# Attention scores on the whole TensorE array, with the causal mask as operand rows, in place of two heads on two halves of the rows

## What was changed

The operand rows of one head now fill 127 rows of the array: rows 0 to 47 the split queries or keys, rows 48 and 49 the maximum (zero in the first pass), rows 50 to 61 the bias, rows 62 to 64 and 65 to 126 the mask. A diagonal block is one matmul with all 127 rows; the blocks off the diagonal are one matmul with rows 0 to 64, in which the three extra mask rows contribute nothing of weight. The separate mask matmuls are gone. The arrays q_aug and k_aug have one slot for each of 16 heads in place of 8; the loads of operand rows are one DMA for each of the two arrays and group in place of two, those of the maxima two in place of four. The mask rows are written once, at the start, for every head. Scores are emitted once in each step.

```diff
+MROW = NSPLIT
+BIAS = MROW + 2
+SINGLE = BIAS + NBIAS
+SINGLES = [P - 2, P - 4, P - 3]
+OFF_ROWS = SINGLE + len(SINGLES)
+PAIRS = (P - 4) // 2
+ROWS = OFF_ROWS + PAIRS
...
 def slot_of(g, h):
-    return 2 * g + h % 2
+    return G * g + h
...
+            def constant_rows(p):
+                sp.dma_start(q_aug[p][BIAS:SINGLE], aug_q).then_inc(aug_in[p], 16)
+                sp.dma_start(k_aug[p][MROW:SINGLE], aug_k).then_inc(aug_in[p], 16)
+                for aug, mask in ((q_aug, mask_q), (k_aug, mask_k)):
+                    sp.dma_start(aug[p][SINGLE:ROWS],
+                                 mask.rearrange("r (o t) -> r o t", o=1).to_broadcast([ROWS - SINGLE, H, T]))\
+                      .then_inc(aug_in[p], 16)
...
-                for aug, dram in ((q_aug, q_dram), (k_aug, k_dram)):
-                    for u in range(2):
-                        first = head_of(g, 2 * u)
-                        sp.dma_start(aug[p][HALF * u:HALF * u + NSPLIT, 2 * g:2 * g + 2],
-                                     dram[p][:, :, first:first + 3:2].rearrange("s d h t -> (s d) h t"))\
-                          .then_inc(aug_loaded[p][g], 16)
+                first = head_of(g, 0)
+                for aug, dram, rows in ((q_aug, q_dram, NSPLIT + 2), (k_aug, k_dram, NSPLIT)):
+                    sp.dma_start(aug[p][0:rows, G * g:G * (g + 1)], dram[p][:, first:first + 2 * G - 1:2])\
+                      .then_inc(aug_loaded[p][g], 16)
...
             # first pass
-                pe.matmul(s1_of(b, g, i)[:, col:col + cols], q_aug[p][row:row + NKEY, slot, q * P:(q + 1) * P],
-                          k_aug[p][row:row + NKEY, slot, 0:cols], start=(n == 0), stop=False)
-            def mask_first_pass(b, g, i):
-                h, q = P1_UNITS[i][0]
-                pe.matmul(diagonals(s1_of(b, g, i), P1_DIAGONALS[q]), mq_b[half_of(h):half_of(h) + HALF, :],
-                          mask_blocks(mk_b, h, P1_DIAGONALS[q]), start=False, stop=True).then_inc(s1_full, 1)
+                for h, q in P1_UNITS[i]:
+                    slot, queries = slot_of(ng, h), slice(q * P, (q + 1) * P)
+                    if q:
+                        pe.matmul(bank[:, col:col + q * P], q_aug[p][0:OFF_ROWS, slot, queries],
+                                  k_aug[p][0:OFF_ROWS, slot, 0:q * P], start=True, stop=True)
+                    col += q * P
+                    last = pe.matmul(bank[:, col:col + P], q_aug[p][0:ROWS, slot, queries],
+                                     k_aug[p][0:ROWS, slot, queries], start=True, stop=True)
+                    col += P
+                last.then_inc(s1_full, 1)
...
             # second pass
-                pe.matmul(s2_bank[i % 2][:, col:col + WIDTH[j]], k_aug[p][row:row + KROWS, slot, j * P:(j + 1) * P],
-                          q_aug[p][row:row + KROWS, slot, j * P:T], start=(n == 0), stop=False)
-            def mask_second_pass(i):
-                h, j = P2_UNITS[i][0]
-                pe.matmul(diagonals(s2_bank[i % 2], P2_DIAGONALS[j]), mk_b[half_of(h):half_of(h) + HALF, :],
-                          mask_blocks(mq_b, h, P2_DIAGONALS[j]), start=False, stop=True).then_inc(s2_full, 1)
+                for h, j in P2_UNITS[i]:
+                    slot, keys, w = slot_of(g, h), slice(j * P, (j + 1) * P), WIDTH[j] - P
+                    last = pe.matmul(bank[:, col:col + P], k_aug[p][0:ROWS, slot, keys],
+                                     q_aug[p][0:ROWS, slot, keys], start=True, stop=True)
+                    col += P
+                    if w:
+                        last = pe.matmul(bank[:, col:col + w], k_aug[p][0:OFF_ROWS, slot, keys],
+                                         q_aug[p][0:OFF_ROWS, slot, (j + 1) * P:T], start=True, stop=True)
+                    col += w
+                last.then_inc(s2_full, 1)
...
             def scores(b, g, k):
                 unit = unit_at(k) if live(NG * b + g + 1) else None
-                passes = [(*slot, i) for i in range(N2) for slot in due(SLOT_STEP["second pass"] + i, b, g, k)]
-                for n in range(2):
-                    if unit is not None:
-                        first_pass(b, g, unit, n)
-                    for slot in passes:
-                        second_pass(*slot, n)
                 if unit is not None:
-                    mask_first_pass(b, g, unit)
-                for *_, i in passes:
-                    mask_second_pass(i)
+                    first_pass(b, g, unit)
+                for i in range(N2):
+                    for slot in due(SLOT_STEP["second pass"] + i, b, g, k):
+                        second_pass(*slot, i)
...
             def iteration(b):
                 for at, s, g, k in slots(b):
-                    if k % 2 == 0:
-                        scores(b, g, k)
-                        scores(b, g, k + 1)
+                    scores(b, g, k)
```

More of the change, by code:

```diff
@@ L51 @@
 NBIAS = 12
-HALF = P // 2
 FAR = -1e30
@@ L56 @@
 PART_ROWS = {"q": [(0, 3, 5), (1, 4), (2,)], "k": [(0, 1, 2), (3, 4), (5,)]}
-NKEY = NSPLIT + NBIAS
-KROWS = NKEY + 2
-NSLOT = H // 2
+MROW = NSPLIT
[5 more added lines that the diff above has]
+ROWS = OFF_ROWS + PAIRS
 NP = NG // 2
@@ L74 @@
 J_ORDER = [0, 1, 3, 2]
-P1_DIAGONALS = {3: slice(3, 4), 1: slice(1, 4, 2), 0: slice(0, 4, 3)}
-P2_DIAGONALS = [slice(0, 1), slice(0, 4, 3), slice(0, 4, 2)]
 EXPS_OF = {0: 4, 1: 8, 3: 8, 2: 10}
@@ L95, in slot_of @@
 def slot_of(g, h):
-    return 2 * g + h % 2
-def half_of(h):
-    return HALF * (h // 2)
+    return G * g + h
 SLOT_STEP = {
@@ L231, with build @@
 }
-def build(nc, x, w_a, w_f, w_b, decay, ln_w, mu, b_cols, bo_row, ident, mask_q, mask_k, pos, aug_q, aug_k, out):
+def build(nc, x, w_a, w_f, w_b, decay, ln_w, mu, b_cols, bo_row, ident, mask_q, mask_k, pos, aug_q, aug_k, zero_rows, out):
     ctx = ExitStack()
@@ L254, in build @@
         id_f = sb("id_f", [P, P])
-        mq_b = sb("mq_b", [P, P], BF16)
-        mk_b = sb("mk_b", [P, P], BF16)
         w_table = sb("w_table", [P, T])
@@ L313, in build @@
         parts = {n: sb(f"{n}parts", [P, 3, T], BF16) for n in "qk"}
-        q_aug = [sb(f"q_aug{p}", [P, NSLOT, T], BF16) for p in range(2)]
-        k_aug = [sb(f"k_aug{p}", [P, NSLOT, T], BF16) for p in range(2)]
+        q_aug = [sb(f"q_aug{p}", [P, H, T], BF16) for p in range(2)]
+        k_aug = [sb(f"k_aug{p}", [P, H, T], BF16) for p in range(2)]
         v_aug = [sb(f"v_aug{p}", [P, NT, H, VW]) for p in range(2)]
-        q_dram = [nc.dram_tensor(f"q_dram{p}", [6, HD, H, T], BF16, kind="Internal").ap() for p in range(2)]
-        k_dram = [nc.dram_tensor(f"k_dram{p}", [6, HD, H, T], BF16, kind="Internal").ap() for p in range(2)]
+        q_dram = [nc.dram_tensor(f"q_dram{p}", [NSPLIT + 2, H, T], BF16, kind="Internal").ap() for p in range(2)]
+        k_dram = [nc.dram_tensor(f"k_dram{p}", [NSPLIT, H, T], BF16, kind="Internal").ap() for p in range(2)]
         bmax = [sb(f"bmax{p}", [P, G, 2, NT - 1]) for p in range(2)]
@@ L333, in build @@
         o_t = xr["ffn2"]
-        ident_in, table_in, cols_in, masks_in = (sem(n) for n in ("ident_in", "table_in", "cols_in", "masks_in"))
-        bw_in, weights_in, aug_in = sem("bw_in"), sem("weights_in"), sem("aug_in")
+        ident_in, table_in, cols_in, zeros_in = (sem(n) for n in ("ident_in", "table_in", "cols_in", "zeros_in"))
+        bw_in, weights_in = sem("bw_in"), sem("weights_in")
+        aug_in = [sem(f"aug_in{p}") for p in range(2)]
         fills, values_set = sem("fills"), [sem(f"values_set{p}") for p in range(2)]
@@ L534, in _ @@
             sp.dma_start(wb[:], w_b).then_inc(weights_in, 16)
-            sp.dma_start(mq_b[:], mask_q).then_inc(masks_in, 16)
-            sp.dma_start(mk_b[:], mask_k).then_inc(masks_in, 16)
             for p in range(2):
-                for u in range(2):
-                    sp.dma_start(q_aug[p][HALF * u + NSPLIT:HALF * u + NKEY], aug_q[u]).then_inc(aug_in, 16)
-                    sp.dma_start(k_aug[p][HALF * u + NSPLIT:HALF * u + KROWS], aug_k[u]).then_inc(aug_in, 16)
+                sp.dma_start(q_dram[p][NSPLIT:NSPLIT + 2], zero_rows).then_inc(zeros_in, 16)
+            def constant_rows(p):
[5 more added lines that the diff above has]
+                      .then_inc(aug_in[p], 16)
+            constant_rows(0)
+            constant_rows(1)
             def m_rows_in(s, g, b):
@@ L548, in m_rows_in @@
                 for r in range(2):
[L549 to L552, removed]
+                    sp.dma_start(dst[MROW + r:MROW + r + 1, G * g:G * (g + 1), :].rearrange("o h (i q) -> o (h i) q", q=P),
+                                 m_rows[p][r][:]).then_inc(m_loaded[p], 16)
             def parts_to_dram(b, n):
@@ L560, in parts_to_dram @@
                     for copy in PART_ROWS[n][i]:
-                        sp.dma_start(dram[copy].rearrange("d h t -> h d t"), parts[n][:, i, :])\
+                        sp.dma_start(dram[HD * copy:HD * (copy + 1)].rearrange("d h t -> h d t"), parts[n][:, i, :])\
```

(71 more changed lines are left out.)

## The program it belongs to

```python
x = x + _L0_attn_a_ref(_layernorm(x), ...)      # retention: four 128x128 products, a cumulative sum
x = x + _L0_ffn_ref(_layernorm(x), ...)
x = x + _L0_attn_b_ref(_layernorm(x), ...)      # below
x = x + _L0_ffn_ref(_layernorm(x), ...)

def _L0_attn_b_ref(x, Wq, bq, Wk, bk, Wv, bv, Wo, bo):
    ...
    scores = jnp.einsum('bhqd,bhkd->bhqk', q, k) * scale
    scores = scores + _alibi_bias_causal(l, scores.dtype)[None]   # -slope * |i - j|, -inf above the diagonal
    attn = jax.nn.softmax(scores, axis=-1)
    out = jnp.einsum('bhqk,bhkd->bhqd', attn, v)
    ...
```

## Baseline

| | |
|---|---|
| time, median of 3 runs | 490.99 us (489.7 to 494.55) |
| the profiled execution's own time | 495.21 us |
| its span | 493.4 us |
| mean granted TensorE clock | 0.95 |
| TensorE matmul busy | 443.3 us (90%) |
| TensorE weight load busy | 235.8 us (48%) |
| VectorE busy | 363.4 us (74%) |
| ScalarE busy | 269.0 us (55%) |
| GpSimd busy | 202.0 us (41%) |
| DMA traffic | 32.33 MB, 40657 packets |
| TensorE's longest waits between 100 and 400 us | 5.8 us for the maxima's rows by DMA, 2.9 us for VectorE in the retention |

### Its profile

How to read it: one execution, slowest core, us unless ns; L and a number is a source line. 1 busy time by engine, 2 the same in 40 slices (tenths; PEclk the granted TensorE clock), 3 DMA queues, 4 the chain that set the end, 5 groups by cost and what they waited for, 6 DMA issues and landing times. The chain is left out here.

```text
span 493.4 us, 10273 instructions
## 1 busy us (share of the span) xinstructions
PE 443.3 (90%) x3800; PEld 235.8 (48%) x3800; DVE 363.4 (74%) x877; ACT 269.0 (55%) x494; POOL 202.0 (41%) x312
## 2 busy tenths in 40 slices
PE   8768679879999999999999998899999999989884
PEld 7537443434354545454545444444545444434353
DVE  7636448769689968997799779885999769775123
ACT  3220404456675767477656765567466855755521
POOL 3132565222638173817472656275444404003020
PEclk9989979779999999899989999999899999998897
DMA  8100363410134014410431042104220350000000
GB/s 175 34 22 1 86 187 92 140 34 23 27 104 130 24 33 119 117 37 24 130 111 42 25 128 92 40 23 120 62 81 24 106 153 3 3 24 2 1 23 21
DMA packets 40657, 32.33 MB, mean 66 GB/s; under 512 B 6968, under 2 KB 40120, under 8 KB 40504
## 3 DMA queue, kind: packets, MB, share of 16 engines
q1 hardware_dynamic: 39888, 31.15, 23.0%
q10 hardware_dynamic: 720, 0.53, 0.5%
HBM read 16.72 MB, written 14.68 MB: 64 GB/s over the span
## 5 line engine op out<-in xcount | busy, mean ns | idle before, releaser
L786 ACT ACTIVATE pt<-s_bank 128x512 f32<-128x512 f32 x320 | 176.1, 597 | 105.8 <-PE s_bank L1303 103.2
L1297 PE MATMUL s_bank<-q_aug,k_aug 62*128 62x384 bf16 (+3 forms) x512 | 109.2, 308 | 13.7 <-DMA q_aug<-m_rows 7.7
L1266 PE MATMUL s_bank<-k_aug,q_aug 60*128 60x384 bf16 (+3 forms) x512 | 107.5, 308 | 5.0 <-DMA k_aug<-k_dram 2.9
L1010 DVE TENSOR_REDUCE bmax<-s_bank 128x4 f32<-128x512 f32 x128 | 81.1, 682 | 27.9 <-PE s_bank L1272 27.5
L1319 PE MATMUL o_bank<-pt,v_aug 128*32 128x512 f32 (+3 forms) x1024 | 94.4, 466 | 0.2 <-ACT pt L786 0.2
L1004 DVE TENSOR_REDUCE negm<-s_bank 128x1 f32<-128x512 f32 x128 | 82.0, 680 | 12.0 <-PE s_bank L1272 12.0
L1303 PE MATMUL s_bank<-mq_b,mk_b 64*128 64x256 bf16 (+1 forms) x320 | 75.2, 256 | 0.0
L1272 PE MATMUL s_bank<-mk_b,mq_b 64*128 64x256 bf16 (+1 forms) x320 | 72.6, 256 | 0.0
L1266 PEld LDWEIGHTS s_bank<-k_aug,q_aug 60*128 60x128 bf16 x512 | 34.8, 95 | 73.2 <-issue 21.9
L1297 PEld LDWEIGHTS s_bank<-q_aug,k_aug 62*128 62x128 bf16 x512 | 34.4, 95 | 47.5 <-ACT pt L786 28.9
L1006 DVE TENSOR_REDUCE negm<-s_bank 128x2 f32<-128x512 f32 x64 | 40.9, 679 | 15.9 <-PE s_bank L1272 15.9
(11 more groups left out here) (182 smaller groups left out, 726.2 us busy)
## 6 DMA issues: line engine op xcount, KB each, us to landing
q_dram<-qparts SPq DMA_DIRECT2D x48, 128.0 KB, 2.4
k_dram<-kparts SPq DMA_DIRECT2D x48, 128.0 KB, 2.4
q_aug<-q_dram SPq DMA_DIRECT2D x64, 96.0 KB, 2.4
k_aug<-k_dram SPq DMA_DIRECT2D x64, 96.0 KB, 2.5
x_in<-x SPq DMA_DIRECT2D x8, 256.0 KB, 3.0
q_aug<-m_rows SPq DMA_DIRECT2D x128, 2.0 KB
out<-dx_ffn SPq DMA_DIRECT2D x7, 256.0 KB, 2.3
k_aug<-aug_k SPq DMA_DIRECT2D x4, 112.0 KB
```

The lines of the kernel that those rows point to most:

```text
L786: act.activation(pt[s % 2][:, a:a + T], s2_bank[i % 2][:], ACT.Exp).then_inc(exp_done, 1)
L1010: dve.tensor_reduce(bmax[nxt][:, h].rearrange("p a c -> p (a c)")[:, 2:], bank[:].rearrange("p (j k) -> p j k", j=NT), AX.X, ALU.max).then ...
L1266: pe.matmul(s1_of(b, g, i)[:, col:col + cols], q_aug[p][row:row + NKEY, slot, q * P:(q + 1) * P], k_aug[p][row:row + NKEY, slot, 0:cols], ...
L1297: pe.matmul(s2_bank[i % 2][:, col:col + WIDTH[j]], k_aug[p][row:row + KROWS, slot, j * P:(j + 1) * P], q_aug[p][row:row + KROWS, slot, j * ...
```

## On the chip

Slower: a run takes 3.7% more time than it did.

The changed kernel took 511.11 us (median of 4 runs, 508.04 to 516.24), against 492.02 us for the kernel before in the same comparison. The ratio is 1.0366, with a 95% interval of 1.0314 to 1.0418: slower by 3.7%.

The account below looks back on a forecast made before the run. The prediction took TensorE to bound the kernel: 491 us, plus 43 for score columns, plus 8 for changes between score and float32 work, minus 6 from idle time, gave 536 us, range 522 to 552.

Parts of the forecast that it names:

- TensorE is the limit, and the kernel gains what its stream gains: Mid-run, TensorE busy 97.27 and 94.52 of 100 us bounds the kernel; whatever length its instruction stream gains, the kernel gains.
- 43 us for score columns that no longer run two heads side by side: Score matmuls: per group 3.1 us on two halves becomes 4.5 us in sequence; 32 x 1.35 = 43 us added.
- the one well-matched pair from which the forecast was taken: Two matmuls on opposite row halves starting together at 290.21, next pair 0.28 us later; read as 0.44 ns a column.
- 8 us more for changes between score work and float32 work: Single-step score sections add changes to and from float32 work, at 0.09 us each, costing 8 us.
- The 0.09 us at the end of a score section: Section from 290.21 to 290.86: 0.65 us less 2 x 0.28 for columns, taken as one change's price.
- three more in each group: Single-step sections were to add some three changes between score and float32 work per group, together 8 us.
- 6 us taken back by idle time: TensorE's 3 to 5 idle us of each 100 were to absorb perhaps 6 us of the added time.
- Nothing for the larger constant rows: Larger constant rows are loaded early, while the DMA is little used; counted as no added time.
- The way to the other side, halves that do not really overlap and a kernel of 434 us: Halves' overlap only modelled, so 131,072 removed mask columns save 57 us, to 434 us; faster by over 1% given 0.02.

## Review

### Why the prediction was wrong

The main cause of the slowdown is the emission of the scores in sections of one step, a part of the change that the title doesn't name. With the scores on the whole array and only the double steps put back, the kernel took 492.88 us, 0.5% over the kernel before (1.0016 to 1.0082); with the single steps it took 511.11 us, 3.7% over. The single step by itself, on the old halves with separate masks, made 521.01 us (1.0623), against 490.54 us for the kernel before in the same comparison. The forecast was 536 us (522 to 552): the direction was right, the size more than double, and the cause that it named was not the one that counts.

- **TensorE is the limit, and the kernel gains what its stream gains.** The stream did bound it, but its order mattered as much as its length. Between 200 and 400 us its busy share fell from 95 to 97% down to 92 to 93%. From the first to the last turning of the maxima, waits rose from 32.3 to 50.6 us; with the double steps back they were 31.7 us.
- **43 us for score columns that no longer run two heads side by side.** The mechanism was right: 0.43 ns a column, and the masks do ride along free. The term was too large. Four groups needed 13.79 us before and 18.16 after, that is 4.4 us more in place of 5.4, since the halves did not overlap quite as well as in the one well-matched pair from which the forecast was taken. Eight such iterations would make 35 us, an estimate.
- **8 us more for changes between score work and float32 work.** This is the step that failed, and the sign of the term was wrong. The 0.09 us at the end of a score section was read rightly from the trace, but put down to the change of work, where it belongs to the change of tile shape: from halves of the rows to the whole array and back. The change abolishes that shape. Changes of shape of every kind were 394 before and 180 after (those to and from the 32-column product), which gave back 20 us (214 fewer at 0.095 us) in place of costing 8. So this term was off by 28 us, the largest miss of the sum. With the score matmuls of the changed kernel cut down to 64 rows there were 442 changes, again at 0.095 us (and the kernel took 551.79 us, in part at half clock). The count of three more in each group was off too: on the halves, single steps raise the changes from 394 to 442, half of that. In the Trainium skill, "TensorEngine Tiling (Array Packing)", section "Key Properties", names the drain of TensorE at a change of tiling mode; the trace puts its price at 0.095 us.
- **6 us taken back by idle time.** The sign was wrong too: the waits rose by 18 us, which makes this term off by 24 us the other way. The forecast treated the single step as a matter of how many sections there are. What it does is to put other float32 work between the scores and those who use them, while the table of steps stays as it was. In the changed kernel TensorE waits 24 times for an exponential, 8.0 us, against 6 times and 1.3 us with double steps (15 times and 3.7 us in the kernel before), all from 80 to 450 us; and it waits 4.4 us for a ScalarE copy that stands behind an exponential whose scores are emitted too late, against nothing.
- **Nothing for the larger constant rows.** A small term, but not nothing. From 20 to 40 us the DMA share rose from 0.05 to 0.94, TensorE's wait for the first operand rows grew from 2.9 to 5.3 us, and the first turning of the maxima came at 81.75 us in place of 78.97. Whether the mask rows or the larger transfers of operand rows did it was not isolated.
- **The way to the other side, halves that do not really overlap and a kernel of 434 us.** It did not come. With whole array and double steps the scores of four groups took 18.30 us against 13.79: the halves do overlap.

So two large terms, both from the whole array, largely cancel: 4.5 us more for scores and 3.0 us less for changes of shape in four groups, with 0.9 us less for waits and the rest, which leaves 0.5 us (50.96 against 50.41). On that comes the single step with 3.2 us (54.17), nearly all of it waits.

What stays open is why the pair of steps serves this table so well. A lead of one step for every section is not it: the changed kernel with each single section emitted a step earlier took 518.53 us, with 14.9 us of waits for exponentials. Nor is it two bad places: with the scores of step 1 and of step 5 moved it took 505.18 us. There 12.0 and 2.7 us of waits went away, yet all waits fell by only 7 us, and the 6 us of time are not clear of noise. One possible explanation is that two banks for two steps let ScalarE use the float32 work of both steps together, while single steps need enough of it in each; this was only argued. Whether a table of steps laid out for single sections would win the time back was not tried.

The two profiled executions also differ in the granted clock. From the first to the last turning of the maxima the time grew by 15.5 us, from 377.5 to 393.0: some 28 us more for scores, 20 less for changes of shape, 18 more for waits, and some 11 less for the float32 work, which the change leaves alone. The kernel before was at half clock for 27.3 us of this stretch and the kernel after for 10.2. How much of this belongs to the change and how much to those two executions can't be told apart, so the comparisons above take an iteration without half clock.

### What to carry to other kernels

Split a change that touches both the shape of the matmuls and their order into its two halves before forecasting, since here the shape came out nearly even and the order made the loss. A gap at the boundary between two kinds of matmul may belong to the tile shape: compare a boundary that changes the shape with one that doesn't, and multiply by the number of changes. When TensorE's stream serves two other engines through two or three banks, ask for every reordered section who uses it next and what now stands ahead of it; a table tuned for one order is not neutral under another.

### What the runs showed of the hardware

At full clock a change between half-row tiles, the whole array and 32-column tiles cost 0.094 to 0.097 us, taken as the median of each combination and direction that occurs in the traces before, after and with 64 rows. A change of data type alone, from bf16 scores to a float32 product on the whole array, cost nothing that shows: in the kernel after such a pair starts 0.06 us apart, the pace of the 128 columns themselves.

Of all runs the granted clock was lowest where the scores used only one half of the rows with nothing beside it, 0.895 to 0.917 over its six runs against 0.952 to 0.973 in the four of the kernel after. From the profiled executions: 0.80 from 100 to 200 us as the mean of its two levels (1.2 and 2.4 GHz), while TensorE was busy for 96.85 us of it; the kernel after had 0.97 there with 91.67 us busy. The cause was not isolated.
